# Attention pipeline of a transformer layer: turns of the mixed rows one unit later, output projections in units 15 and 0, value products of two units in a row

**Profiler page.** One profiled execution on the slowest core, in us unless ns is written; L12 is line 12 of the kernel. 1 busy time (PEld: TensorE's weight loads), 2 busy tenths in 40 slices (PEclk: granted clock), 3 DMA queues, 4 the chain that ended last, 5 costly groups with the idle time before them and its releaser, 6 DMA issues.

```text
span 1976.0 us, 41730 instructions
## 1 busy us (share of the span) xinstructions
PE 1767.3 (89%) x12978; PEld 1441.8 (73%) x12979; DVE 1259.3 (64%) x3124; ACT 995.8 (50%) x2315; POOL 789.6 (40%) x966
## 2 busy tenths in 40 slices
PE   5999999999999999878999959999999999588785
PEld 3666666666666666557888849999999999366674
DVE  7778888888888877755666565333333333176565
ACT  2567766676766666663333334444444444134343
POOL 3455555555555554553776630000000000555551
PEclk8899999999999988978989979999999999699998
DMA  6555656666655555433544332222222222356664
GB/s 121 86 87 88 108 100 106 108 108 106 105 105 105 104 94 97 95 106 116 178 137 140 127 116 67 72 73 73 72 74 72 72 72 77 120 149 153 167 139 75
DMA packets 170143, 205.94 MB, mean 104 GB/s; under 512 B 22066, under 2 KB 136691, under 8 KB 170003
## 3 DMA queue, kind: packets, MB, share of 16 engines
q1 hardware_dynamic: 146962, 161.26, 36.8%
q0 software_dynamic: 20736, 41.96, 8.2%
q10 hardware_dynamic: 2304, 0.93, 0.3%
HBM read 84.34 MB, written 68.81 MB: 78 GB/s over the span
## 4 chain that ended last, share of the span: by engine, by line
PE 66%; ACT 7%; DVE 7%; issue 7%; another core or an unknown queue 6%; POOL 3%; DMA 1%; SPq 1%; ACTq 1%; POOLq 0%; DVEq 0%
PE bank L2390 5%; PE bank L1609 5%; PE bank L2391 4%; PE bank L2392 4%; PE bank L1666 4%; PE bank L494 4%; PE bank L496 4%; PE bank L495 4%; PE bank L1631 4%; PE bank L1611 3%; PE bank L1610 3%; ACT prob L1047 3%; PE bank L2411 3%; PE bank L2413 2%
## 5 line engine op out<-in xcount | busy, mean ns | idle before, releaser
L2533 POOL DMA_INDIRECT f_y<-yg_scratch,index_all x128 | 128.0, 1000 | 576.6 <-DMA yg_scratch<-b_y 517.0
L912 POOL TENSOR_SCALAR_AFFINE_SELECT prob<-prob 128x512 f32<-128x512 f32 x256 | 162.9, 636 | 390.4 <-ACT prob L1047 390.2
L1047 ACT ACTIVATE prob<-bank 128x512 f32<-128x512 f32 (+1 forms) x512 | 248.7, 539 | 109.0 <-PE bank L1653 106.3
L2281 DVE TENSOR_TENSOR b_h<-b_h,bank 128x352 f32<-128x352 f32 x136 | 70.8, 521 | 293.2 <-ACT b_h L2229 293.2
L1372 DVE COPY_PREDICATED bank<-from_prev,bank 128x512 f32<-128x512 int32 x192 | 133.0, 693 | 103.7 <-PE bank L1631 99.7
L1375 DVE TENSOR_REDUCE row_max<-bank 128x4 f32<-128x512 f32 x256 | 177.3, 692 | 28.9 <-PE bank L1631 21.8
L2390 PE MATMUL bank<-wgu_h,bxT_h 128*128 x544 | 180.7, 332 | 1.5 <-DVE bxT_l L2276 0.6
L2391 PE MATMUL bank<-wgu_l,bxT_h 128*128 x544 | 177.2, 326 | 0.0
L2392 PE MATMUL bank<-wgu_h,bxT_l 128*128 x544 | 176.5, 324 | 0.0
L2229 ACT ACTIVATE b_h<-bank 128x352 f32<-128x352 f32 x136 | 63.0, 463 | 213.1 <-PE bank L2392 213.1
L1666 PE MATMUL bank<-prob,v_sb 128*32 128x256 f32 (+1 forms) x2048 | 163.1, 373 | 0.5 <-ACT pvT L1054 0.5
(11 more groups left out here) (339 smaller groups left out, 5144.5 us busy)
## 6 DMA issues: line engine op xcount, KB each, us to landing
bx<-xg_scratch SPq DMA_DIRECT2D x136, 128.0 KB, 2.0
yg_scratch<-b_y SPq DMA_DIRECT2D x136, 128.0 KB, 1.7
kS<-qk_h SPq DMA_DIRECT2D x128, 128.0 KB, 3.8
qS<-qk_h SPq DMA_DIRECT2D x128, 128.0 KB, 5.9
x_in<-in_L_attn_x_dram SPq DMA_DIRECT2D x16, 512.0 KB, 4.9
kS<-qk_l SPq DMA_DIRECT2D x64, 128.0 KB, 4.9
qS<-qk_l SPq DMA_DIRECT2D x64, 128.0 KB, 6.5
x_res<-in_L_attn_x_dram SPq DMA_DIRECT2D x16, 512.0 KB, 3.8
```

The source lines that it names most:

```text
L912: op = e.affine_select(out=own, in_=own, compare_op=ALU.is_gt, fill=0.0, base=0, pattern=[[0, HG], [1, P]], channel_multiplier=-1)
L1047: e.activation(prob[:, u % SLOTS, 2 * hp:2 * hp + 2, 0:w], src[:, :, 0:w], ACT.Exp, scale=SCALE).then_inc(keyed.frees[hp], 1)
```

**Starting point.**

| | before |
|---|---|
| time, median of 3 | 1978.34 us (1975.6 to 1980.74) |
| the profiled execution | 1977.82 us, span 1976.0 us |
| busy share: TensorE matmul, VectorE, ScalarE, GpSimd | 89%, 64%, 50%, 40% |
| 400 to 500 us, inside the attention: the same four | 93.73, 85.32, 70.19, 56.08 of 100 us |
| mean granted TensorE clock: whole span, 400 to 500 us | 0.944, 1.00 |

**Reference program.**

```python
local = _local_attention(heads(q), heads(k), heads(v))      # softmax over the last 128 keys of each row
pooled = x.reshape(B, nlat, chunk, D).mean(axis=2)
rq = (x @ rq_w + rq_b)...
rk, rv = jnp.split(pooled @ rkv_w + rkv_b, 2, axis=-1)
lscores = jnp.einsum('bhsd,bhld->bhsl', rq, rk) * lscale
lattn = jax.nn.softmax(jnp.where(lat_allowed[None, None], lscores, NEG), axis=-1)
remote = jnp.einsum('bhsl,bhld->bhsd', lattn, rv)... @ rout_w + rout_b
gate = jax.nn.sigmoid(local @ gl_w + remote_h @ gr_w)
mixed = gate * local + (1.0 - gate) * remote_h
return mixed @ out_w + out_b
x = x + _layernorm(_L0_attn_ref(_layernorm(x), ...))
```

**Patch.** The two turns of the mixed rows (`turn_mix`) go from units 12 and 13 to 13 and 14, with their copies and differences on ScalarE and VectorE. The output projections go from units 14 and 15 to unit 15 and unit 0 of the following round, the second of them ahead of the key projection of unit 0. For that, the result `out1` moves from the first bank to the third, ahead of `m1`, and the latent scores `ls1` move from the second bank to the first, where they stand right ahead of `k0`. The value products are no longer made in each unit: each odd unit makes those of two units, one behind the other, at its end. The copies of their sums (`keep_pv`) come a unit earlier on ScalarE, and the two `gate_mix` of unit 10 on VectorE go to units 10 and 11.

```diff
--- before.py
+++ after.py
@@ -383,13 +383,14 @@
             step_lata = [sem("step_lata0"), sem("step_lata1")]
 
 
-            uses = [["k0", "v0", "v2", "r1", "r2", "k1", "lT0", "xT1", "mix1", "out1"],
-                    ["q0", "v1", "r0", "v3", "a2", "r3", "q1", "xT0", "mix0", "out0", "ls1"],
-                    ["m1", "rkv", "a0", "a1", "m2", "a3", "rq", "m3", "lT1", "lo", "m0", "ls0"]]
+            uses = [["k0", "v0", "v2", "r1", "r2", "k1", "lT0", "xT1", "mix1", "ls1"],
+                    ["q0", "v1", "r0", "v3", "a2", "r3", "q1", "xT0", "mix0", "out0"],
+                    ["out1", "m1", "rkv", "a0", "a1", "m2", "a3", "rq", "m3", "lT1", "lo", "m0", "ls0"]]
             stage = {name: 1 for names in uses for name in names}
             stage.update({name: 0 for name in ("xT0", "xT1")})
             stage.update({name: 2 for name in ("m1", "m2", "m3", "lT0", "lT1", "lo")})
             stage.update({f"{kind}{n}": 3 for kind, count in (("a", T), ("r", T), ("mix", 2), ("out", 2)) for n in range(count)})
+            stage["out1"] = 4
             front = Rounds(uses, stage, SEQS, [sem(f"front_full{b}") for b in range(3)], [sem(f"front_free{b}") for b in range(3)])
             FB = [psum[6], psum[7], psum[5]]
             PV = psum[4]
@@ -1141,18 +1142,21 @@
                     before, after = i - 2, i + 2
                     for u in range(UNITS):
                         if u == 0 and live(before):
-                            keep_att(before, 1)
-                        if u == 3 and live(prev):
-                            keep_pv(prev, G - 1)
-                        if u in (7, 11, 15) and live(i):
-                            keep_pv(i, (u - 7) // T)
+                            keep_att(before, 0)
                         if u == 4 and live(prev):
                             keep_local(prev, 0)
                             keep_remote(prev, 0)
                         if live(i):
                             exps(i, u)
-                        if u == 0 and live(nxt):
-                            head_high(nxt, 1, 0)
+                        if u == 2 and live(prev):
+                            keep_pv(prev, G - 1)
+                        if u in (6, 10, 14) and live(i):
+                            keep_pv(i, (u - 6) // T)
+                        if u == 0:
+                            if live(before):
+                                keep_att(before, 1)
+                            if live(nxt):
+                                head_high(nxt, 1, 0)
                         if u == 1:
                             if live(nxt):
                                 head_high(nxt, 0, 0)
@@ -1208,16 +1212,14 @@
                             turned_latents(i)
                         if u == 11 and live(after):
                             turned_x(after)
+                        if u in (13, 14) and live(prev):
+                            mix_high(prev, u - 13)
                         if u == 12:
-                            if live(prev):
-                                mix_high(prev, 0)
                             if live(i):
                                 latent_out(i)
                             if live(before):
                                 normed(2, before, x_res, (0, 1))
                         if u == 13:
-                            if live(prev):
-                                mix_high(prev, 1)
                             if live(nxt):
                                 minus_max(nxt, 1 - buf, 0)
                             if live(before):
@@ -1226,8 +1228,6 @@
                             pooled(after)
                         if at(i, SEQS) and u == 15:
                             gate_silu(act, 0, 0, h_f)
-                        if u == 15 and live(prev):
-                            keep_att(prev, 0)
 
                 def opening():
                     with nc.allow_non_contiguous_dma(reason="512 biases, once"):
@@ -1246,6 +1246,7 @@
                 act.wait_ge(split, ALL_SPLIT)
                 for i in range(SEQS + 1):
                     body(i, i % 2)
+                keep_att(SEQS - 1, 0)
                 keep_att(SEQS - 1, 1)
                 hidden_high(act, 0, 0, h_f, h_h)
                 for n in (1, 2, 3):
@@ -1502,6 +1503,8 @@
                             maxima(nxt, u + AHEAD - UNITS)
                         if u == 0 and live(i):
                             latents_a(i, 1)
+                        if u == 0 and live(before):
+                            att_stats(before, 0)
                         if u == 1:
                             if live(nxt):
                                 head_low(nxt, 1, 0)
@@ -1552,17 +1555,16 @@
                                 gate_out(prev)
                         if at(i, SEQS) and u == 10:
                             take_logits(dve, "b", 0)
-                        if u == 10 and live(prev):
-                            gate_mix(prev, 0)
-                            gate_mix(prev, 1)
+                        if u in (10, 11) and live(prev):
+                            gate_mix(prev, u - 10)
                         if at(i, SEQS) and u == 11:
                             choose_first(dve, "b", 0)
                         if u in (11, 12) and live(after):
                             xT_low(after, u - 11)
                         if at(i, SEQS) and u == 12:
                             rows_low(dve, 0)
-                        if u in (13, 14) and live(prev):
-                            mix_low(prev, u - 13)
+                        if u in (14, 15) and live(prev):
+                            mix_low(prev, u - 14)
                         if at(i, SEQS) and u == 15:
                             hidden(dve, 0, 0, h_f)
                             for n in range(2 * C, SHARED):
@@ -1570,8 +1572,6 @@
                         if u == 15:
                             if live(nxt):
                                 latents_a(nxt, 0)
-                            if live(prev):
-                                att_stats(prev, 0)
 
                 norm_stats(0, (0, 1, 2, 3))
                 norm_scale(0)
@@ -1582,6 +1582,7 @@
                 setup_values()
                 for i in range(-1, SEQS + 1):
                     body(i, i % 2)
+                att_stats(SEQS - 1, 0)
                 att_stats(SEQS - 1, 1)
                 hidden_low(dve, 0, 0, h_f, h_h, h_l)
                 choose_second(dve, "b", 0)
@@ -1796,16 +1797,17 @@
                         op = e.matmul(dst, ones_r[:, :], bias_o[:, :], start=False, stop=True)
                     op.then_inc(front.full(name), 1)
 
-                def weigh(i, prev, buf, u):
-
-                    if u >= LAG:
-                        if live(i):
-                            weigh_values(i, buf, u - LAG)
-                    elif live(prev):
-                        weigh_values(prev, 1 - buf, UNITS + u - LAG)
+                def weigh_pair(i, prev, buf, u):
+
+                    for n in (u - LAG, u - LAG + 1):
+                        if n >= 0:
+                            if live(i):
+                                weigh_values(i, buf, n)
+                        elif live(prev):
+                            weigh_values(prev, 1 - buf, UNITS + n)
 
                 def body(i, buf):
-                    prev, nxt, after = i - 1, i + 1, i + 2
+                    before, prev, nxt, after = i - 2, i - 1, i + 1, i + 2
                     for u in range(UNITS):
                         if u + AHEAD < UNITS:
                             if live(i):
@@ -1814,10 +1816,11 @@
                             window(nxt, 1 - buf, u + AHEAD - UNITS)
                         if live(i):
                             keyed_scores(i, buf, u)
-                        if u % T != LAG:
-                            weigh(i, prev, buf, u)
-                        if u == 0 and live(nxt):
-                            project(nxt, 1, 0)
+                        if u == 0:
+                            if live(before):
+                                project_out(before, 1)
+                            if live(nxt):
+                                project(nxt, 1, 0)
                         if u == 1:
                             if live(i):
                                 turn_max(i, 1)
@@ -1874,8 +1877,8 @@
                                 turn_x(after, 1)
                             if live(i):
                                 latent_values(i)
-                        if u in (12, 13) and live(prev):
-                            turn_mix(prev, u - 12)
+                        if u in (13, 14) and live(prev):
+                            turn_mix(prev, u - 13)
                         if u == 13 and live(nxt):
                             turn_max(nxt, 0)
                         if at(i, SEQS) and u == 13:
@@ -1883,13 +1886,12 @@
                             for c in range(C):
                                 pe.wait_ge(*small.read(0, f"xT{c}a"))
```

(14 more changed lines are left out.)

**Outcome.** Run time went up by 1.3%.

The changed kernel takes 2006.86 us against 1980.82 us, medians of 10 runs each: ratio 1.0132, 95% interval 1.0102 to 1.0161. It is slower, by 26 us. The profiled execution has a span of 2009.7 us, against 1976.0 us; the profiled executions took 4.6 us more than the median after and 3.0 us less than the median before. Of the 13 executions of the kernel before on the third chip of the experiments, 4 were over 1.5% longer than the fastest there and count as slow, and its median (1974.0 us) and the ratios leave them out. Both profiles execute the same 41730 instructions.

The account below looks back on a forecast made before the run. Attention was taken as bound by TensorE, except units 9 to 12, waiting for VectorE's maxima. Savings of 1.5 us a round against 1.5 us added, by unit-by-unit count +0.1 us, gave 1980 us, 8 times in 10 between 1964 and 1993.

Parts of the forecast that it names:

- k0's wait: In unit 0, k0 must wait until VectorE has read ls1, behind the maxima: 1.0 us a round added.
- The wait ahead of the turns of the mixed rows: Waits for GpSimd's sum are 1.25 us a round, mostly not time won, 1.05 us in unit 12: 0.5 us saved.
- the turn put elsewhere: The turn moved out of unit 12 now lies where TensorE is the bound: 0.4 us a round added.
- Exponentials that no longer stand behind a waiting copy: On ScalarE, exponentials no longer stand behind a copy that waits: 0.3 us a round saved.
- Pairs save: Paired value products drop one change between matmul kinds: 0.12 us each, 6 pairs where TensorE bounds, 0.7 us a round saved.
- The strongest way to a slower kernel: Value-product pairs save nothing, the change of kind being hidden: 0.7 us more in 16 rounds, about 1991 us; slower overall 0.31.

Follow-up runs that it names:

- the pairs alone: The kernel before with only the value products changed, each odd unit making those of two units at its end: 2006.54 us, ratio 1.0072.
- the moves alone: The changed kernel with value products in each unit again and sum copies at their old places, leaving moved turns, output projections and banks: 2005.35 us, ratio 1.0058.
- both edits: The changed kernel with VectorE reading ls1 ahead of unit 0's maxima and ScalarE's copies of the value sums at their old places: 1981.97 us, ratio 1.0037.

**Why the prediction was wrong.**

The prediction was 1980 us, 1964 to 1993 us, as likely faster as slower. The kernel took 2006.9 us, ratio 1.0132, outside the range. The main cause of the outcome is two waits that the change's order built in. One is of the key projection k0 (20.0 us in all), which stands in its bank behind ls1, read by VectorE behind the row maxima of unit 0. The other is of the projection rq, which waits for a read on ScalarE that now stands behind the copy of the value sums (14.3 us, 4.2 us before). With VectorE's read put ahead of the maxima and ScalarE's copies put back, and all else as in the changed kernel, it took 1982.0 us on a chip where the changed kernel took 2008.3 us and the kernel before 1974.0 us (ratio 1.0037, 0.9993 to 1.0081), and of the 30.8 us by which the change delays the routing 22.8 us were gone.

The prediction had k0's wait, and at its right size. Its sum failed on what it left out: the wait of rq, a wait in unit 15 for the exponentials, and the first rounds and the handover, which it took as plain rounds. With those terms at nothing, savings seemed to balance the wait of k0.

Point by point, in a round in which the clock doesn't drop (50.7 us before, 51.65 us after, so +0.95 us, where +0.1 us was predicted):

- **k0 waits for the reading of ls1: right.** Predicted 1.0 us, measured 1.06 us. With the reading ahead of the maxima the total went from 20.0 to 3.8 us and the routing started 16.0 us earlier.
- **rq waits until ScalarE has read a3 (the last block of the local result, turned): missed.** The prediction had no term for the copies of the sums, which the diff moves a unit earlier on ScalarE. The copy of 0.60 us falls between the exponentials and the read, and rq waits 0.98 us for 0.25 us: +0.73 us, the largest term left out. With the copies put back rq's wait was 0.49 us, the total fell from 14.3 to 7.4 us, and a round from 51.65 to 51.2 us. So the copy makes 0.49 us of the 0.73 us. The rest, 0.24 us, comes with the pairs: in unit 6 no value product lies over the exponentials any more. With the pairs alone the total was 7.4 us too, with the moves alone 4.2 us.
- **The wait ahead of the turns of the mixed rows is for the most part not time won: right.** Before, a round held 1.05 and 0.23 us for `rem` and 0.86 and 0.44 us for the maxima, 2.58 us in all; after, 0.87 and 1.57 us for the maxima, 2.44 us. The prediction had -0.5 us for the waits and +0.4 us for the turn put elsewhere, together -0.1 us, and the waits' sum fell by 0.14 us.
- **Exponentials that no longer stand behind a waiting copy: won, but with a larger wait in its place.** Predicted -0.3 us, and the wait of 0.30 us in unit 14 is gone. In unit 15 a new one of 0.58 us stands, so the two together are +0.28 us:

```profile
448.72 0.50 PE L1653 MATMUL bank<-qS,kS 49*128 49x256 f32 x4 [0.30 <-ACT prob L1047]
450.84 1.06 ACT L1047 ACTIVATE prob<-bank 128x512 f32<-128x512 f32 x2
```

```profile
413.15 0.40 PE L1654 MATMUL bank<-qS,kS 49*128 49x256 f32 x4
414.82 1.06 ACT L1048 ACTIVATE prob<-bank 128x512 f32<-128x512 f32 x2
```

ScalarE starts the exponentials of unit 14 late in both kernels, 2.12 us behind their scores before (448.72 to 450.84) and 1.67 us after (413.15 to 414.82). Before, the output projection of unit 14 (1.76 us, 449.51 to 451.27) lay over that. It has moved out of the unit, so TensorE comes to the scores of unit 15 earlier and waits. That is read from the two timelines; no run put it back alone.

- **Pairs save: right, mis-sized.** Predicted 0.12 us for a pair and 0.7 us for a round. A pair of full width takes 1.00 us to its follower (419.10 to 420.10) for two times 0.57 us before (456.81 to 457.38), 0.14 us less. The waits of the round went from 3.13 to 5.06 us, +1.93 us, and the round grew by 0.95 us, so the pairs and what else is not a wait gave back about 1.0 us; 8 pairs at 0.14 us would be 1.1 us, an estimate. By the Trainium skill, page "TensorEngine Tiling (Array Packing)", Key Properties, a change of the tiling mode drains TensorE, and a pair has one change less; the 0.14 us agree in kind, though no run here shows that it is the drain that is saved. The group before, with its follower:

```profile
456.81 0.64 PE L1666 MATMUL bank<-prob,v_sb 128*32 128x256 f32 x8
457.38 0.50 PE L1609 MATMUL bank<-xT_h,wqk_h 128*128 128x512 f32 x1
```

- **What isn't a plain round: left out.** The prediction took 16 equal rounds. Of the 30.8 us at the start of the routing, rounds 0 and 1 hold 7.6 us and the stretch behind round 14 holds 7.7 us, half of it all, with an eighth of the rounds and the handover. In unit 0 of rounds 0 and 1 TensorE has no output projection to do, so it comes to k0 earlier and waits 2.9 and 3.4 us. In the handover, from unit 9 of round 15 to the routing, its waits sum to 21.3 us for 14.4 us. Rounds 2 to 14 hold 15.4 us, 12.4 us by the 0.95 us of a plain round, and 3.0 us by rounds in which the clock drops, which cost 14.2 us over the plain round for 11.2 us before.

The waits of the handover, where they differ most; before (840 to 897 us) and after (864 to 928 us):

```profile
PE bank L2120 <- DVE member L684: 2.9, 1, 2.9
PE bank L580 <- DVE rt L653: 2.7, 1, 2.7
...
PE bank L1653 <- ACT prob L1047: 0.8, 1, 0.8
```

```profile
PE bank L2123 <- DVE member L685: 4.8, 1, 4.8
PE bank L1654 <- ACT prob L1048: 4.1, 4, 1.3
PE bank L581 <- DVE rt L654: 3.5, 1, 3.5
```

In round 15 the windows have ended, TensorE is light, and it waits for each unit's exponentials; even units have no value product to lay over them. That this is why `prob` costs 4.1 us was not tried by itself, but the kernel with both edits still has 4.0 us there and that with the pairs alone still loses 5.5 us in this stretch.

The strongest way to a slower kernel that the prediction named, pairs that save nothing, was not what happened: they save 0.14 us each. Yet the pairs alone, in the schedule before, made the kernel slower, 2006.5 us against 1991.3 us (ratio 1.0072). Without value products in the light unit 12 TensorE waited 34.4 us for GpSimd's sum, not 20.0 us, and in most rounds it then ran for a few us at the lower clock, in one of them for 6 us at a granted clock of 0.50. Without drops of the clock a round would take 50.5 us with the pairs alone (an estimate from its undisturbed quarters), no more than the 50.7 us before, so by this estimate the 12.3 us that rounds 2 to 14 lose there are time at the lower clock. The moves alone cost 0.6% (ratio 1.0058), for the most part by k0's wait: with that read earlier, the routing started at 903.0 us and not at 913.7 us (896.2 us before).

What stays open: with both edits the routing still starts 8.0 us later than before (904.2 us for 896.2 us), although rounds 2 to 14 are 7.0 us shorter. Rounds 0 and 1 and the handover lose 4.5 and 9.4 us. The moves with the read of ls1 put first lose 3.8 and 6.0 us there, the pairs alone 0.9 and 5.5 us, so the first rounds lose mostly by the moves and the handover by both; which of the moved parts does it was not separated. The missing value product of unit 6 and the new wait in unit 15 were not tried by themselves either.

**What to carry to other kernels.**

A result that is put ahead of another in a shared bank must be followed to its reader: on the reader's engine, what stands ahead of that read, and when does its own trigger come? Do this for every line of the diff on every engine, the small copies too, since 0.6 us of copy on an engine that is 69% busy cost TensorE 0.49 us a round. Ask of every piece of work that moves what it lay over where it stood: 1.76 us of projection had covered the late exponentials of a unit. Batching to save 0.14 us takes away what covered the waits in the units between; and a schedule of many equal rounds is to be counted at its first and last rounds by themselves, where half of this loss lay.

**What the hardware showed that was not expected.**

- Two gaps of 1.62 and 0.80 us within 4 us, with 1.94 us busy, were followed by 6 us at a granted clock of 0.50, and four transposes took 1.12 us for 0.66 us. The longest wait of that kernel for `rem` was 2.0 us. The same loss of clock comes with the gaps of the other kernels too, but not in each round: in the changed kernel two waits of 0.87 and 1.57 us stood ahead of a round that kept the full clock and took 51.64 us, and the same two, within 0.01 us, ahead of the next, in which the granted clock was 0.57 over 4 us and which took 53.75 us.
- Up to round 7 these drops fell in the same rounds on two chips (rounds 4 and 5 took 53.68 and 54.00 us on the one, 53.65 and 53.98 us on the other), so up to there they hang on the schedule more than on the chip; from round 8 on they differed. A kernel whose rounds took 51.24 us (the sums copied later) had none of them over ten rounds.
